# Small per-row tensors of a four-layer graph network move from SBUF to PSUM, and layer 3 scans its messages where TensorE left them

### Which function is being tuned?

```python
edge_index = jnp.stack([src, dst])
h = relu(layernorm(x)); x = x + L0(h, edge_attr, edge_index)   # edge MLP, segment sum, node MLP
h = relu(layernorm(x)); x = x + L1(h, src, dst, edge_type)     # 32 relations, 30 bases, mean, self weight
h = relu(layernorm(x)); x = x + L2(h, src, dst)                # cosine attention over the edges of src
h = relu(layernorm(x)); x = x + L3(h, src, dst)
# L3:
msg = x_con[src] @ W.T + b
agg = segment_sum(msg, dst) / (deg + 1e-6)
h = relu(agg)
mu = mean(h); var = mean((h - mu) ** 2)
out = (h - mu) * rsqrt(var + 1e-5) * gamma + beta
```

### What was edited?

Per-row sums, inverse roots, the layer's totals, gamma, beta, layer 1's `part` and layer 2's staircase of ones (`earlier`) are placed in PSUM banks instead of SBUF. Most VectorE operations that took two tensors from SBUF then take one of them from PSUM. The staircase is one float32 row of 512, cut to length for each tile, in place of four bfloat16 ones. In layer 3 ScalarE's copy with the bias is gone: TensorE first adds the bias, in three bfloat16 parts against ones, into bank 1 or 3, then the product, and the scan reads the bank. The start of the kernel splits one more bias.

```diff
@@ -219,10 +219,10 @@
-        k.b3c = sb("b3c", [D, 1])
...
+        k.b3_parts = sb("b3_parts", [BIAS_ROWS, D], BF16)
...
@@ -519,20 +520,22 @@
+                vec.memset(k.b3_parts[:, :], 0.0).then_inc(bias_v, 1)
...
-                vec.wait_ge(bias_in, 32)
+                vec.wait_ge(bias_in, 48)
...
-                    vec.wait_ge(bias_v, 2 + 4 * n)
+                    vec.wait_ge(bias_v, 3 + 5 * n)
...
-                    vec.wait_ge(bias_v, 3 + 4 * n)
+                    vec.wait_ge(bias_v, 4 + 5 * n)
...
+                    vec.tensor_copy(k.b3_parts[row, :], bias_part[row, 2, :]).then_inc(bias_v, 1)
...
@@ -735,9 +738,9 @@
-        sums = k.sb("sums", [NP, 2, NG], F32, ctx)
+        sums = k.bank[3][0:NP, 0:2 * NG].rearrange("p (m j) -> p m j", m=2)
...
-        inverse = k.sb("inverse", [NP, 2, NG], F32, ctx)
+        inverse = k.bank[3][0:NP, 2 * NG:4 * NG].rearrange("p (m j) -> p m j", m=2)
...
@@ -1260,12 +1263,12 @@
-        stats = sb("l1_stats", [P, TG])
+        stats = k.bank[7][:, 0:TG]
...
-        inverse = sb("l1_inverse", [P, TG])
+        inverse = k.bank[7][:, TG:2 * TG]
...
-        part = sb("l1_part", [P, TG, D])
+        part = k.bank[6][:, 0:TG * D].rearrange("p (t d) -> p t d", d=D)
...
@@ -1460,9 +1463,9 @@
-        stats = sb("l2_stats", [P, TG, 2])
+        stats = k.bank[7][:, 0:SIDES].rearrange("p (t s) -> p t s", s=2)
...
-        inverse = sb("l2_inverse", [P, SIDES])
+        inverse = k.bank[7][:, SIDES:2 * SIDES]
...
@@ -1474,7 +1477,8 @@
-        earlier = sb("l2_earlier", [P, TG, GS], BF16)
+        stairs = sb("l2_stairs", [P, GS])
+        earlier = k.bank[6]
...
@@ -1522,11 +1526,11 @@
-                pool.memset(earlier[:, :, :], 1.0).then_inc(consts, 1)
+                pool.memset(stairs[:, :], 1.0).then_inc(consts, 1)
...
-                pool.affine_select(out=earlier[:, :, :], in_=earlier[:, :, :], compare_op=ALU.is_gt, fill=0.0,
-                                   base=0, pattern=[[P, TG], [-1, GS]], channel_multiplier=1).then_inc(consts, 1)
+                pool.affine_select(out=stairs[:, :], in_=stairs[:, :], compare_op=ALU.is_gt, fill=0.0,
+                                   base=GS - P, pattern=[[-1, GS]], channel_multiplier=1).then_inc(consts, 1)
...
@@ -1556,6 +1560,8 @@
+                vec.tensor_copy(earlier[:, :], stairs[:, :]).then_inc(consts, 1)
+                vec.wait_ge(consts, 5)
...
@@ -1577,7 +1583,7 @@
-                                                     in1=earlier[:, t, 0:upto], op0=ALU.mult, op1=ALU.mult,
+                                                     in1=earlier[:, GS - upto:], op0=ALU.mult, op1=ALU.mult,
...
@@ -1744,19 +1750,20 @@
-        total = sb("l3_total", [P, TG])
+        small = k.bank[7]
+        total = small[:, 0:TG]
+        node_total = small[0:NP, TG:TG + OUT_G]
+        stats = small[:, 32:32 + 2 * TG].rearrange("p (m t) -> p m t", m=2)
+        inverse = small[:, 40:40 + 2 * TG].rearrange("p (m t) -> p m t", m=2)
+        gamma, beta = k.bank[6][:, 0:D], k.bank[6][:, D:2 * D]
...
-        node_total = sb("l3_node_total", [NP, OUT_G])
...
-        stats = sb("l3_stats", [P, 2, TG])
...
-        inverse = sb("l3_inverse", [P, 2, TG])
...
-        msg = sb("l3_msg", [D, 2, GS])
...
@@ -1766,7 +1773,11 @@
-        turned, ht_done, m_done, msg_done = sem("l3_turned"), sem("l3_ht_done"), sem("l3_m"), sem("l3_msg_done")
+        turned, ht_done, m_done = sem("l3_turned"), sem("l3_ht_done"), sem("l3_m")
+        consts = sem("l3_consts")
+
+        def messages(g):
+            return k.bank[1 + 2 * g.buf][0:D, :]
...
@@ -1812,6 +1823,10 @@
+                vec.tensor_copy(gamma, k.gamma_b[:, :]).then_inc(consts, 1)
+                vec.tensor_copy(beta, k.beta_b[:, :]).then_inc(consts, 1)
+                vec.wait_ge(consts, 2)
+
...
@@ -1883,12 +1898,12 @@
-                        vec.wait_ge(msg_done, g.n + 1)
+                        vec.wait_ge(m_done, g.n + 1)
...
-                        vec.tensor_tensor_scan(agg[:, g.buf, :], k.same[0:D, bass.ds(g.n * GS, GS)], msg[:, g.buf, :],
+                        vec.tensor_tensor_scan(agg[:, g.buf, :], k.same[0:D, bass.ds(g.n * GS, GS)], messages(g),
...
@@ -1896,14 +1911,14 @@
-                        vec.tensor_tensor(own, own, k.beta_b[0:parts, :].unsqueeze(1).to_broadcast([parts, count, D]), ALU.add).then_inc(outed, 1)
+                        vec.tensor_tensor(own, own, beta[0:parts, :].unsqueeze(1).to_broadcast([parts, count, D]), ALU.add).then_inc(outed, 1)
...
-                        vec.tensor_tensor(x_dst(last), y[:, :, :], k.gamma_b[:, :].unsqueeze(1).to_broadcast([P, TG, D]),
+                        vec.tensor_tensor(x_dst(last), y[:, :, :], gamma.unsqueeze(1).to_broadcast([P, TG, D]),
...
@@ -1925,10 +1940,6 @@
-                        act.wait_ge(m_done, g.n + 1)
-                        if g.from_second():
-                            act.wait_ge(scanned, (g - 2).n + 1)
-                        act.activation(msg[:, g.buf, :], k.bank[1][0:D, :], ACT.Identity, bias=k.b3c[:, 0:1]).then_inc(msg_done, 1)
...
@@ -1957,10 +1968,12 @@
-                        if g.from_first():
-                            pe.wait_ge(msg_done, g.n)
+                        if g.from_second():
+                            pe.wait_ge(scanned, (g - 1).n)
...
-                        pe.matmul(k.bank[1][0:D, :], k.w3[:, :], ht[:, :], start=True, stop=True).then_inc(m_done, 1)
+                        pe.matmul(messages(g), k.b3_parts[:, :], k.ones[:, :].unsqueeze(1).to_broadcast([BIAS_ROWS, TG, P]),
+                                  start=True, stop=False)
+                        pe.matmul(messages(g), k.w3[:, :], ht[:, :], start=False, stop=True).then_inc(m_done, 1)
...
...
```

More of the change, by code:

```diff
@@ L283, in prepare @@
         flag = sb("flag", [1, 1], I32)
-        bias_left = sb("bias_left", [BIAS_ROWS, 2, D])
-        bias_part = sb("bias_part", [BIAS_ROWS, 2, D], BF16)
+        bias_left = sb("bias_left", [BIAS_ROWS, 3, D])
+        bias_part = sb("bias_part", [BIAS_ROWS, 3, D], BF16)
         rel_iota = sb("rel_iota", [P, RELS // 2], I32)
@@ L363, in _ @@
                 sp.dma_start(bias_left[:, 1, :], k.b_rel.partition_broadcast(BIAS_ROWS)).then_inc(bias_in, 16)
+                sp.dma_start(bias_left[:, 2, :], k.b3.partition_broadcast(BIAS_ROWS)).then_inc(bias_in, 16)
                 sp.dma_start(coeff[:, :], k.coeff_t[:, :]).then_inc(coeff_in, 16)
@@ L371, in _ @@
                          (k.bm1[:, :], k.b_m1.unsqueeze(1)), (k.bm2[:, :], k.b_m2.unsqueeze(1)),
-                         (k.bu1[:, :], k.b_u1.unsqueeze(1)), (k.b3c[:, :], k.b3.unsqueeze(1)),
+                         (k.bu1[:, :], k.b_u1.unsqueeze(1)),
                          (k.gamma_b[:, :], k.gamma.partition_broadcast(P)),
@@ L651, in _ @@
                 vec.wait_ge(idx_ready, 7)
-                vec.wait_ge(bias_v, 14)
+                vec.wait_ge(bias_v, 18)
 def unrolled(groups, skew, step):
```

### Where does the old version spend its time?

How to read it: one execution, slowest core, us unless ns; L and a number is a source line. 1 busy time by engine, 2 the same in 40 slices (tenths; PEclk the granted TensorE clock), 3 DMA queues, 4 the chain that set the end, 5 groups by cost and what they waited for, 6 DMA issues and landing times. The chain is left out here.

```text
span 2975.0 us, 35190 instructions
## 1 busy us (share of the span) xinstructions
PE 1904.6 (64%) x8572; PEld 1163.0 (39%) x8572; DVE 2247.8 (76%) x4619; ACT 924.0 (31%) x1921; POOL 2105.9 (71%) x1778
## 2 busy tenths in 40 slices
PE   2778785999995777777773777777773345553000
PEld 1556662444442222222222766666763122222000
DVE  2899994888885999999994888888885998886000
ACT  0454552555552222122211333333331223332000
POOL 0777776777755566656644888888876887788787
PEclk9998987999997999999995555555555555555555
DMA  5344442222221111111111333333334651112222
GB/s 175 106 130 125 126 122 72 54 61 64 65 55 36 32 36 38 38 38 40 40 31 29 46 43 47 46 43 47 46 41 127 230 203 38 20 7 11 14 15 14
DMA packets 186557, 189.79 MB, mean 64 GB/s; under 512 B 115140, under 2 KB 125644, under 8 KB 186208
## 3 DMA queue, kind: packets, MB, share of 16 engines
q1 hardware_dynamic: 86139, 136.76, 14.5%
q0 software_dynamic: 100352, 52.39, 14.3%
HBM read 115.03 MB, written 83.20 MB: 67 GB/s over the span
## 5 line engine op out<-in xcount | busy, mean ns | idle before, releaser
L1414 PE MATMUL bank<-l_z,l_wrel 128*64 128x512 f32 x1568 | 396.8, 629 | 136.6 <-DVE l_z L1319 136.6
L1319 DVE SCALAR_TENSOR_TENSOR l_z<-l_types,relcol,bank 128x2048 f32<-128x2048 f32 x196 | 458.9, 2342 | 12.9 <-PE bank L1437 12.0
L1708 PE MATMUL bank<-l_v,l_equal 128*128 128x65 f32 x1568 | 346.0, 419 | 48.7 <-DVE l_equal L1574 26.3
L1548 POOL DMA_INDIRECT sum_table<-l_sums,l_add_ring x196 | 316.9, 1617 | 82.7 <-issue 58.2
L1708 PEld LDWEIGHTS bank<-l_v,l_equal 128*128 128x128 f32 x1568 | 338.2, 332 | 66.5 <-issue 66.5
L673 POOL DMA_INDIRECT out_dram<-slots,last_idx x196 | 317.0, 1617 | 66.5 <-issue 62.9
L673 POOL DMA_INDIRECT x_table<-slots,last_idx x196 | 195.0, 995 | 212.4 <-DVE slots L1367 163.7
L668 POOL DMA_INDIRECT slots<-in_x_dram,src_idx x196 | 220.3, 1124 | 134.8 <-issue 127.8
L668 POOL DMA_INDIRECT slots<-sum_table,src_back x196 | 251.6, 1284 | 70.4 <-issue 57.4
L673 POOL DMA_INDIRECT x_table<-l_x,last_idx x196 | 202.1, 1031 | 94.1 <-issue 54.4
L1945 PE MATMUL bank<-flip,l_h 128*64 128x128 f32 x392 | 95.0, 424 | 241.7 <-DVE l_h L136 241.7
(11 more groups left out here) (266 smaller groups left out, 4343.3 us busy)
## 6 DMA issues: line engine op xcount, KB each, us to landing
x_table<-res SPq DMA_DIRECT2D x96, 256.0 KB, 2.1
sum_table<-l_zeros SPq DMA_DIRECT2D x49, 292.5 KB
l_types<-type_row SPq DMA_DIRECT2D x49, 256.0 KB, 3.3
l_key_row<-src_row SPq DMA_DIRECT2D x49, 256.0 KB, 3.8
l_node_sums<-sum_table SPq DMA_DIRECT2D x16, 780.0 KB, 6.5
rows<-in_x_dram SPq DMA_DIRECT2D x48, 256.0 KB, 2.6
l_outs<-x_table SPq DMA_DIRECT2D x16, 768.0 KB, 8.3
out_dram<-l_outs SPq DMA_DIRECT2D x16, 768.0 KB, 3.7
```

What stands on the lines that cost most here:

```text
L1319: vec.scalar_tensor_tensor(out=z[:, n % 2], in0=types[:, g.buf], scalar=k.relcol[:, n * WIDE:n * WIDE + 1], in1=k.bank[g.buf][:, :].unsque ...
L1414: pe.matmul(k.bank[3 + g.buf][at:at + D, :], wrel[:, n, :], z[:, n // WIDE % 2, n % WIDE, :], start=n < 2, stop=n >= PAIRS - 2).then_inc(z ...
L1548: pool.indirect_dma_start(k.sum_table[:, :], bass.IndirectOffsetOnAxis(ap=add_ring[:, g.buf, t:t + 1], axis=0), sums[:, g.buf, t, :], None ...
L1708: mm = pe.matmul(k.bank[5 * g.buf][:, t * (D + 1):(t + 1) * (D + 1)], equal[:, u, t * P:(t + 1) * P], v[:, u, :], start=u == 0, stop=u == ...
```

### What were the times without the change?

| | |
|---|---|
| time, median of 3 runs | 2977.64 us (2977.17 to 2978.8) |
| the profiled execution | 2976.67 us, span 2975.0 us |
| TensorE busy | 1904.6 us, 64% |
| VectorE busy | 2247.8 us, 76% |
| ScalarE busy | 924.0 us, 31% |
| GpSimd busy | 2105.9 us, 71% |

### What was predicted before the run?

GpSimd's indirect DMAs, stretched by VectorE, were taken to bound layers 2 and 3; gathers 37 and 5 us, scatters 8, layer 2 8, less some 5 for waits, together 53 us, giving 2925 us, range 2893 to 2955.

### Faster or slower?

The kernel now needs 2.7% less time.

The kernel after the change takes 2894.91 us in the median of 4 runs (2893.16 to 2900.17), beside 2977.4 us of the kernel before in the same comparison: a ratio of 0.9728 with a 95% interval of 0.9711 to 0.9745, or 81 us less. The forecast was 2925 us, 2893 to 2955. The profiled execution has a span of 2898.5 us.

What follows compares the result with a forecast made beforehand.

Steps and rivals of the forecast that it cites:

- this cause: Layers 2 and 3: VectorE operations on two SBUF tensors stretch GpSimd's indirect DMAs; one operand in PSUM should free GpSimd.
- Layer 3's gathers, the largest term: Layer 3: the first 104 DMAs should lose about 37 of 56 us, and the 92 later gathers may give 5.
- two thirds of the 56 us: First 190 us of layer 3: 104 DMAs busy 154.9 us, against 99 at 0.95 each; about 37 us should go.
- 5 us from the rest: Layer 3: the 92 gathers after the first 190 us may give 5 us.
- waits for landings: Loaded stretch: some 5 us of the gain may come back as GpSimd waits for landings.
- the 42 of the forecast: Layer 3's gathers: about 37 us from the first 104 DMAs and 5 from the 92 later gathers.
- Layer 3's scatters: First 70 scatters took 1.70 us each beside VectorE, the last 126 1.57: 9 us, of which 8 to be had.
- Layer 2: GpSimd busy 484 of 600 us with 359 DMAs; 8 us gain, since the key comparison has one SBUF input and stays.
- Layers 0 and 1: They hang on VectorE and TensorE, whose operations keep their sizes; no gain was counted.
- The strongest case for slower: Loaded DMA queues (205 GB/s) keep the stretch, and PSUM slows VectorE-bound rounds: 3000 us; slower had chance 0.05.
- 60 ns a step: Within the case for slower: PSUM adds some 60 ns to each of four short dependent steps in 98 VectorE-bound rounds.

### Why was the prediction right, and where its sum was short?

**The main cause of the 81 us.** In layer 3, and as it seems in layer 2, GpSimd's indirect DMAs set the time, and a VectorE operation that reads two tensors from SBUF keeps such a DMA from finishing until it has ended itself. With one operand in PSUM it does not. The change moved one operand of most such operations. The proof is a pair of kernels that add the same 128x1536 addition to each of the 17 node rounds of layer 3: with its second operand in SBUF the kernel took 2909.07 us and layer 3's gathers 281.3 us, with it in PSUM 2898.22 and 270.8, where the kernel after the change has 270.6. The forecast named this cause, and it held. Two operations of each node round weigh most: with only their two operands (the node totals and beta) moved to PSUM, the kernel before took 2929.7 us against 2961.94, 32 us less.

The Trainium skill, "SBUF — State Buffer", section "SBUF: two separate sides", says that VectorE and GpSimd share one pair of SBUF ports as an exclusive lock, and that an operation with two SBUF inputs is one of those that take it, against a GpSimd operation that reads SBUF. The traces of layer 3 agree in which operations hold and which do not: the addition above, and the scan, which held scatters by 0.9 us with its messages in SBUF and not at all with them in a bank. No run shows the ports themselves. The same page of the Trainium skill says, in the section "A bandwidth-pool intuition that's wrong (but worth ruling out)", that a DMA from GpSimd beside a VectorE `tensor_copy` is blocked until about 115 ns behind the end of the copy. The operations that this change moved hold otherwise: a gather that takes 0.94 us alone ended 0.82 us behind them, and for them the measurement decides. An end 0.12 us behind is in the traces too, in layer 2, where VectorE compares one SBUF tensor with a number for each row, four times in a row (`tensor_scalar`). In the kernel before 25 gathers that began inside such a group took 1.23 to 1.27 us and ended 0.12 us behind its last comparison; in the kernel after it was 21:

```profile
2001.05 1.68 DVE L1574 TENSOR_SCALAR l_equal<-l_key_row,l_away 128x512 f32<-128x512 f32 x4
2001.59 1.25 POOL L668 DMA_INDIRECT slots<-x_table,src_back  x1 [0.31 <-issue]
```

So two SBUF tensors are not the only thing that holds a gather, and this hold stayed in the kernel after.

**What bounds the kernel.** The forecast said that layer 3 is one row of GpSimd's DMAs and VectorE lies beside it. Right: 29 us of additional VectorE work, one operand in PSUM, left the lengths of gathers and scatters within 0.2 us.

**Layer 3's gathers, the largest term.** Forecast: two thirds of the 56 us by which the first 104 DMAs of layer 3 exceeded 0.95 us each, and 5 us from the rest, less 5 that might return as waits for landings, 37 us. Measured: 44.7 us, from 315.3 to 270.6. GpSimd's busy time fell by 44.8 us, near the 42 of the forecast, but the way to the 42 was wrong: I had shared the holds out over single operations, two thirds to the two long ones that moved. Holds are no sum of parts. Before the change the scan and, 0.2 us behind it, the addition of beta held one and the same gather, for 2.6 us a round. And the long operation that stayed on SBUF had held its gathers for only 7.0 us of the 66.6 us by which all 196 exceeded 0.944 us each; after the change it held them for 19.6 of the 21.8 us that were left, because a gather now begins 0.29 us into it instead of 1.21. More went than I had taken to be removable, and a part of it came back; that the two nearly cancel is luck.

For the same reason node totals and beta alone in PSUM, in the kernel before, gave 38.4 us, and put back into SBUF in the kernel after the change they cost 21.2: the two themselves held gathers for 36.1 us there, and the one that stayed held them for 12.9 us less.

The 5 us that I charged for waits for landings did not come: GpSimd was idle for 70.4 us before these gathers and for 70.6 after. Also, the stretch of 190 us from which the forecast counted began 14.6 us behind the first gather, so some 80 gathers came after it and not 92; the first 190 us give the same 1.49 us a DMA.

**Layer 3's scatters.** Forecast 8 us, measured 10.9, from 381.7 to 370.8. The mechanism behind it is sharper than an average. With the scan alone back on SBUF, and ScalarE's copy with it, the scatters took 389.0 us, more than before the change. Each fourth scatter then started just behind the start of a scan and was held 0.9 us, so that four scatters took VectorE's round, 8.4 us instead of 7.5. Without the messages of the scan in PSUM there was no gain there.

**Layer 2.** Forecast 8 us. The traces of before and after differ by 10.7 us, 672.4 against 661.7; two other kernels with layer 2 as before took 669.1 and 669.4 us, and the four others with it as after 661.6 to 662.0, so 7.5 us is the safer number. The size was right. The cause is argued: between the same two traces GpSimd's DMAs of layer 2 took some 12.5 us less busy time (316.9 to 310.3 us in the scatters, 206.4 to 200.4 in the gathers), but no run moved the tensors of layer 2 alone.

**Layers 0 and 1.** Forecast nothing. In the first stage, put into PSUM alone, the kernel's ratio was 0.9992 (0.998 to 1.0004), which fits. Layer 1 took 668.0 us in the profiled execution of the kernel before, 663.7 and 664.4 in two other kernels with the same code there, and 663.2 to 664.4 with its code as after: nothing that is sure.

**The whole.** Layers 2 and 3 by these stages give 7.5 + 44.7 + 10.9 = 63 us, where 53 had been forecast, and the measured ratio is 81 us. Of the rest some 2 us may belong to the first stage. The remaining 16 us are not explained: the profiled execution of the kernel before was 3 to 4 us longer in layers 1 and 2 than kernels with the same code there in later runs, and the first stage differs by up to 11 us between executions with the same code and other granted clocks (505.9 us at 0.87, 495.1 at 0.91). That the measured time still fell into the range, 2 us above its lower end, owes something to luck. In a later comparison the gain looked smaller: the kernel with the additional operation in PSUM, whose layer 3 equals the changed kernel's, had a ratio of 0.9757 (0.974 to 0.9773), 72 us. The changed kernel itself did not run there, and no run shows whether the additional operation costs anything outside layer 3. So the gain is some 72 to 81 us, of which the stages of layers 2 and 3 account for 63.

**The other side.** The strongest case for slower was that the loaded DMA queues stretch the gathers, and that small results in PSUM cost 60 ns a step. Both fell. The gathers got shorter at a higher DMA share, 0.53 against 0.45. In the first stage a row sum into PSUM took 694 ns instead of 686 and an inverse 203 instead of 195, 8 ns a step, and the operation that read the first row sum of a round from PSUM was shorter, 680 ns against 706.

### What carries over to other kernels?

Where GpSimd issues indirect DMAs on the path, look at VectorE's two-input operations beside them, even if VectorE itself is off the path: a gather whose length jumps from its usual 0.94 us, and ends a fixed 0.82 us behind such an operation, names the culprit (a scatter of layer 3, 1.56 us alone, ended some 1.4 us behind). Move one operand to PSUM, a broadcast row or a per-row scalar first, since it costs little room there; begin with long operations, and with those that follow each other closely. Do not expect the gain to be the sum of the holds that you count: the next gather begins at another place, and what is left can hold it longer. Leave none behind that comes once in each round: a faster GpSimd can lock onto it and be back at VectorE's pace.

### What did the runs show that I had not expected?

- Holds of neighbouring operations run together: a gather of 0.94 us took 3.54 us, across a scan of 1.27 us, a reduction of 0.39 us that reads one tensor, and an addition of 1.74 us.
- The price of the same two operations depends on what else holds: 38.4 us in the kernel before, 21.2 us in the kernel after. An operation that nobody touched went from 7.0 to 19.6 us of holds, because the gathers had moved.
- A VectorE operation with one SBUF tensor can hold a gather as well: beside layer 2's comparisons gathers took 1.23 us and more and ended 0.12 us behind the last of them.
- Two independent engines fall into step. With the scan alone reading two SBUF tensors, four scatters took 8.39 us, VectorE's round, and after the change, in 11 of the 17 node rounds, a gather still starts 0.3 us behind the start of the one long operation that is left and takes 2.28 us.
